# A mixture-of-experts block on one core: latent keys and values computed as a pair in TensorE's row halves, and a new order of small work on VectorE and ScalarE

## The edit

The normalised latents are written twice, side by side, so that their transpose fills 128 rows: two copies of the 64 latent channels. Keys, swapped keys and values are then computed with one operand in rows 0 to 63 and one in rows 64 to 127. The `v` turn moves from slot 4 of the next step to slot 5, beside `k`. The `gate_t` turn moves from slot 5 to slot 0 of the next step. VectorE's `choose` moves from slot 2, behind the latent statistics and the query products, to slot 1 behind the maxima; the query products move behind the maxima of slot 2. ScalarE's copy `upper` of the queries moves from slot 3 to slot 4, and POOL's `rotate` and `lower` each by a slot. A fourth buffer holds values.

```diff
-VA_BUFS = 3
+VA_BUFS = 4
-TURNS = {0: (("out_t", -2), ("max_t", 0)), 1: (("wo", -2), ("un_t", 3), ("gate", -3)),
-         2: (("latent", 3), ("q", 3)), 3: (("rank", -3),), 4: (("latent_t", 3), ("v", 2)),
-         5: (("k", 3), ("head_t", -1), ("gate_t", -2))}
+TURNS = {0: (("out_t", -2), ("gate_t", -3), ("max_t", 0)), 1: (("wo", -2), ("gate", -3), ("un_t", 3)),
+         2: (("latent", 3), ("q", 3)), 3: (("rank", -3),), 4: (("latent_t", 3),),
+         5: (("k", 3), ("v", 3), ("head_t", -1))}
...
-        latn = sb("latn", [P, KT, LAT])
-        latT = sb("latT", [LAT, 2, SEQ])
+        latn = sb("latn", [P, KT, 2, LAT])
+        latT = sb("latT", [2 * LAT, SEQ])
...
 # POOL
                     if s == 2 and ok(i + 3):
                         latent_factors(i + 3)
+                    if s == 3 and ok(i + 3):
                         rotate(i + 3, 0)
-                    if s == 3 and ok(i + 3):
+                    if s == 4 and ok(i + 3):
                         lower(i + 3, 0)
...
 # ACT
+            def take_values(b):
+                act.wait_ge(S.taken["k"], n(b))
+                act.wait_ge(S.ov_full[1], n(b - VA_BUFS))
+                ...
+                for k, kind in enumerate("kv"):
+                    ins = act.activation(blocks[:, k * HH:(k + 1) * HH, 0:3:2, 0:MD],
+                                         misc[kind][:, SEQ:SEQ + D].rearrange("p (a c x) -> p a c x", c=2, x=MD), ACT.Copy)
+                ins.then_inc(S.taken["v"], 1)
...
-                    if s == 3 and ok(i + 3):
+                    if s == 4 and ok(i + 3):
                         upper(i + 3, 0)
                     if s == 4 and ok(i + 3):
-                        act.wait_ge(S.turn["v"], n(i + 1))
-                        act.wait_ge(S.turn["k"], n(i + 1))
-                        copy_out("latent_t", i + 3, latT[:, (i + 3) % 2, :], misc["latent_t"][0:LAT, 0:SEQ], ACT.Identity,
+                        act.wait_ge(S.turn["k"], n(i + 2))
+                        copy_out("latent_t", i + 3, latT[:, :], misc["latent_t"][:, 0:SEQ], ACT.Identity,
                                  scale=T.ln_g[:, 0:1], bias=T.ln_b[:, 0:1])
...
+                    if s == 5 and ok(i + 3):
+                        take_values(i + 3)
...
 # DVE
                     if s == 2 and ok(i + 3):
                         latent_stats(i + 3)
-                        rotary_products("q", 0, i + 3)
-                    if s == 2 and ok(i - 3):
-                        choose(i - 3)
...
                     if ok(i + 1):
                         maxima(i + 1, s)
+                    if s == 1 and ok(i - 3):
+                        choose(i - 3)
+                    if s == 2 and ok(i + 3):
+                        rotary_products("q", 0, i + 3)
...
 # PE
+            def keys_and_values(b):
+                free_bank("k", b)
+                free_bank("v", b)
+                pe.wait_ge(S.taken["latent_t"], n(b))
+                sides = [(misc["k"], slice(0, LAT)), (misc["v"], slice(LAT, 2 * LAT))]
+                for bank, half in sides:
+                    pe.matmul(bank[:, 0:SEQ], T.wuk[half, :], latT[half, :], start=True, stop=True)
+                for k, (bank, half) in enumerate(sides):
+                    ins = pe.matmul(bank[:, SEQ:SEQ + D], latT[half, k * P:(k + 1) * P], T.wuv[half, :],
+                                    start=True, stop=True)
+                ins.then_inc(S.turn["k"], 1)
```

More of the change, by code:

```diff
@@ L62 @@
 LATENT_WEIGHTS = {"wdkv": LAT, "wq": P, "wq_swap": P, "wo": D, "cos": SEQ, "sin": SEQ, "norm1": 1}
-LATENT_ROWS = {"wuk": P, "wuk_swap": P, "wuv": D, "ln_g": 1, "ln_b": 1}
+LATENT_ROWS = {"wuk": P, "wuv": D, "ln_g": 1, "ln_b": 1}
 WEIGHTS = {"norm2": 1, "gate": NE, "awq": AH * AD, "awk": P, "awv": AD, "awo": PAIRS * D, "norm_w": 1, "norm_b": 1}
@@ L174 @@
 BANK = {"out_t": 0, "max_t": 1, "wo": 2, "un_t": 0, "gate": 1, "latent": 2, "q": 0, "rank": 1, "latent_t": 2, "v": 0,
-        "k": 1, "head_t": 2, "gate_t": 0}
+        "k": 1, "head_t": 2, "gate_t": 2}
 SCORE_SLOTS = {0: (-1, 4), 1: (-1, 5), 2: (0, 0), 3: (0, 1), 4: (0, 2), 5: (0, 3)}
@@ L217, in __init__ @@
         self.un = sem("mla_un")
-        self.turn = {k: sem(f"mla_{k}_ready") for k, _ in TURN_ORDER}
+        self.turn = {k: sem(f"mla_{k}_ready") for k, _ in TURN_ORDER if k != "v"}
         self.taken = {k: sem(f"mla_{k}_taken") for k, _ in TURN_ORDER}
@@ L529, in norm_latents @@
                 for k in range(KT):
-                    ins = act.activation(latn[:, k, :], lat[:, k, :], ACT.Identity, scale=lrs[:, k:k + 1],
-                                         bias=lshift[:, k:k + 1])
+                    ins = act.activation(latn[:, k, :, :], lat[:, k, :].unsqueeze(1).to_broadcast([P, 2, LAT]),
+                                         ACT.Identity, scale=lrs[:, k:k + 1], bias=lshift[:, k:k + 1])
                 ins.then_inc(S.latn, 1)
+            def take_values(b):
+                act.wait_ge(S.taken["k"], n(b))
+                act.wait_ge(S.ov_full[1], n(b - VA_BUFS))
+                if L and b == 0:
+                    act.wait_ge(L.zeroed, 3)
+                blocks = va[b % VA_BUFS][:, :].rearrange("p (a c x) -> p a c x", c=3, x=VW)
+                for k, kind in enumerate("kv"):
+                    ins = act.activation(blocks[:, k * HH:(k + 1) * HH, 0:3:2, 0:MD],
+                                         misc[kind][:, SEQ:SEQ + D].rearrange("p (a c x) -> p a c x", c=2, x=MD), ACT.Copy)
+                ins.then_inc(S.taken["v"], 1)
             def squares(b):
@@ L569, in _ @@
                         norm_sums(i - 2)
[L570 to L574, removed]
                     if s == 0 and ok(i - 2):
@@ L577, in _ @@
                         copy_out("out_t", i - 2, onT[:, :], misc["out_t"][:, 0:SEQ])
+                    if s == 0 and ok(i - 3):
+                        if L and i == 3:
+                            act.wait_ge(L.rest, 2 * 16)
+                        act.wait_ge(S.turn["gate"], n(i - 4))
+                        copy_out("gate_t", i - 3, xgT[:, :], misc["gate_t"][:, 0:SEQ], scale=T.norm2[:, 0:1])
                     if s in VALUE_SLOTS and ok(i + VALUE_SLOTS[s][0]):
@@ L649, in rotary_products @@
             def rotary_products(kind, which, b):
+                swapped = misc["v"][:, 0:SEQ] if kind == "k" else misc["q"][:, SEQ:2 * SEQ]
                 dve.wait_ge(S.turn[kind], n(b))
@@ L652, in rotary_products @@
                 dve.tensor_tensor(t_cos[:, which, :], misc[kind][:, 0:SEQ], T.cos[:, :], ALU.mult)
-                dve.tensor_tensor(t_sin[:, which, :], misc[kind][:, SEQ:2 * SEQ], T.sin[:, :], ALU.mult)\
+                dve.tensor_tensor(t_sin[:, which, :], swapped, T.sin[:, :], ALU.mult)\
                     .then_inc(S.taken[kind], 1)
@@ L745, in _ @@
                         latent_stats(i + 3)
-                        rotary_products("q", 0, i + 3)
-                    if s == 2 and ok(i - 3):
-                        if L and i == 3:
-                            dve.wait_ge(L.rest, 2 * 16)
-                        choose(i - 3)
                     if s == 3 and ok(i + 4):
@@ L758, in _, with free_bank @@
                         maxima(i + 1, s)
+                    if s == 1 and ok(i - 3):
+                        if L and i == 3:
+                            dve.wait_ge(L.rest, 2 * 16)
+                        choose(i - 3)
+                    if s == 2 and ok(i + 3):
+                        rotary_products("q", 0, i + 3)
         @block.tensor
         def _(pe):
+            def free_bank(kind, b):
+                prev = before(kind, b)
+                if prev and prev[0] == "k":
+                    pe.wait_ge(S.taken["v"], n(prev[1]))
+                elif prev:
+                    pe.wait_ge(S.taken[prev[0]], n(prev[1]))
+            def keys_and_values(b):
[9 more added lines that the diff above has]
+                ins.then_inc(S.turn["k"], 1)
             def turn(kind, b):
-                prev = before(kind, b)
-                if prev:
-                    pe.wait_ge(S.taken[prev[0]], n(prev[1]))
+                free_bank(kind, b)
                 bank = misc[kind]
@@ L783, in turn @@
                     for k in range(KT):
[L784 to L793, removed]
+                        ins = pe.transpose(bank[:, k * P:(k + 1) * P], latn[:, k, :, :].rearrange("p a c -> p (a c)"),
+                                           T.ident[:, :])
                 elif kind == "gate_t":
@@ L837, in turn, with run_turn @@
                 ins.then_inc(S.turn[kind], 1)
+            def run_turn(kind, b):
+                if kind == "k":
+                    keys_and_values(b)
+                else:
+                    turn(kind, b)
             def shifted_scores(b, v):
@@ L920, in _ @@
                             value_products(i + VALUE_SLOTS[s][0], VALUE_SLOTS[s][1])
-                        if ok(i + off):
+                        if kind != "v" and ok(i + off):
                             if i <= 0:
```

(14 more changed lines are left out.)

## The computation

```python
def mla_attention(x, Wq, Wdkv, Wuk, Wuv, Wo, ln_g, ln_b):   # 16 heads of 8
    q = x @ Wq.T                                # split into heads
    latent = layernorm(x @ Wdkv.T, ln_g, ln_b)  # 64 wide
    k = latent @ Wuk.T
    v = latent @ Wuv.T
    q, k = apply_rope(q), apply_rope(k)
    scores = q k^T / sqrt(8), causal
    return (softmax(scores) @ v) @ Wo.T
x = x + mla_attention(rmsnorm(x), ...)
x = x + moe(rmsnorm(x), ...)       # argmax of x @ gate_w.T + gate_b picks the expert
...
x = x + 0.5 * ffn(layernorm(x)); x = x + mqa(layernorm(x)); x = x + 0.5 * ffn(layernorm(x))
```

## Where the time went without the edit

| | |
|---|---|
| median of 3 runs | 1144.93 us (1141.14 to 1151.34) |
| the profiled execution | 1143.27 us, its span 1141.5 us |
| PE matmul busy | 1091.4 us (96%) |
| DVE busy | 794.7 us (70%) |
| ACT busy | 682.2 us (60%) |
| POOL busy | 636.1 us (56%) |
| chain that ended last, by engine | PE 72%, DVE 13%, issue 6%, ACT 4% |
| from 178 to 244 us (inside the first latent attention, 66 us) | PE 65.09, DVE 56.46, ACT 47.25, POOL 58.89 us busy, PEclk 1.00 |

### Profiler output for the unedited kernel

The page is one execution under the profiler, slowest core; times in us unless marked ns, Lnnn a source line. Parts: engine busy times, 40 slices in busy tenths (PEclk is TensorE's granted clock), DMA queues, the critical chain, the costliest instruction groups (busy, mean ns, idle before and its releaser), DMA issues.

```text
span 1141.5 us, 28746 instructions
## 1 busy us (share of the span) xinstructions
PE 1091.4 (96%) x9615; PEld 744.4 (65%) x9615; DVE 794.7 (70%) x2362; ACT 682.2 (60%) x1893; POOL 636.1 (56%) x1206
## 2 busy tenths in 40 slices
PE   8999999999999998999999999999999999999995
PEld 4566677676557755777777776556676767655774
DVE  3778888887434437888888887367888888743443
ACT  4257777776612216888888888126777777661221
POOL 6568988986625550122222222557898898662554
PEclk9989999999999999999999999999999999999998
DMA  5433553342055621000000000042343234206461
GB/s 158 104 106 96 162 155 77 91 106 69 31 218 176 216 78 45 1 2 0 0 1 0 0 2 1 20 93 48 70 106 101 75 90 106 70 30 218 145 231 63
DMA packets 54156, 95.91 MB, mean 84 GB/s; under 512 B 5966, under 2 KB 38170, under 8 KB 54032
## 3 DMA queue, kind: packets, MB, share of 16 engines
q1 hardware_dynamic: 47120, 77.27, 24.8%
q0 software_dynamic: 6912, 17.06, 4.0%
HBM read 36.23 MB, written 25.03 MB: 54 GB/s over the span
## 4 chain that ended last, share of the span: by engine, by line
PE 72%; DVE 13%; issue 6%; ACT 4%; POOL 2%; DMA 2%; SPq 0%; ACTq 0%; DVEq 0%; POOLq 0%
PE mla_mxp L875 6%; PE moe_yp L1220 6%; PE moe_hp L1211 6%; PE mla_ov L897 6%; DVE mla_mx L672 6%; PE mqa_ptp L1631 6%; PE mla_mxp L863 5%; PE mla_st L906 4%; PE mqa_ov L1646 4%; PE mla_st L851 4%; PE mqa_s L1615 3%; PE mla_misc L788 3%; PE mqa_misc L1671 3%; ACT mqa_pr L1444 2%; PE mla_mxp L906 2%
## 5 line engine op out<-in xcount | busy, mean ns | idle before, releaser
L511 ACT ACTIVATE mla_pr<-mla_st 128x512 f32<-128x512 f32 x384 | 208.2, 594 | 123.4 <-PE mla_st L851 123.1
L672 DVE TENSOR_REDUCE mla_mx<-mla_mxp 128x2 f32<-128x512 f32 (+1 forms) x384 | 246.4, 682 | 44.3 <-PE mla_mxp L875 40.4
L439 POOL TENSOR_SCALAR_AFFINE_SELECT mla_pr<-mla_pr 128x256 f32<-128x256 f32 (+1 forms) x384 | 179.5, 486 | 59.7 <-ACT mla_pr L511 54.3
L1444 ACT ACTIVATE mqa_pr<-mqa_s,mqa_nmax 128x256 f32<-128x256 f32 x256 | 118.2, 484 | 0.6
L863 PE MATMUL mla_mxp<-neg,ident_bf 128*128 128x256 bf16 (+1 forms) x384 | 100.6, 313 | 15.6 <-DVE mla_mx L672 14.4
L875 PE MATMUL mla_mxp<-stack 60*128 60x256 f32 (+1 forms) x1024 | 107.5, 309 | 0.0
L875 PEld LDWEIGHTS mla_mxp<-stack 60*128 60x128 f32 x1024 | 72.0, 187 | 44.9 <-issue 34.7
L1147 DVE TENSOR_SCALAR moe_h<-moe_hp,moe_w 128x512 f32<-128x512 f32 x44 | 32.9, 748 | 98.1 <-PE moe_hp L1211 98.1
L1451 ACT ACTIVATE mqa_pt<-mqa_ptp 128x512 f32<-128x512 f32 x128 | 78.1, 610 | 36.8 <-PE mqa_ptp L1631 35.7
L897 PE MATMUL mla_ov<-mla_pr,va 128*32 128x256 f32 (+1 forms) x2048 | 97.8, 332 | 1.8 <-POOL mla_pr L439 1.7
L851 PE MATMUL mla_st<-stack 62*128 62x256 f32 (+1 forms) x1024 | 92.4, 279 | 1.5 <-ACT mla_pr L511 1.5
(11 more groups left out here) (203 smaller groups left out, 2354.0 us busy)
## 6 DMA issues: line engine op xcount, KB each, us to landing
stack<-mla_parts SPq DMA_DIRECT2D x128, 256.0 KB, 4.5
moe_rows<-sorted_rows SPq DMA_DIRECT2D x20, 784.0 KB, 4.5
moe_w<-in_experts SPq DMA_DIRECT2D x22, 578.0 KB, 5.9
sorted_rows<-spare SPq DMA_DIRECT2D x8, 784.0 KB, 3.9
X<-middle SPq DMA_DIRECT2D x3, 512.0 KB, 6.3
moe_rows<-sorted_rows SPq DMA_DIRECT2D x2, 528.0 KB, 4.4
sorted_rows<-mla_rows,mla_pos POOLq DMA_INDIRECT x64, 2.7
middle<-moe_o,moe_ids POOLq DMA_INDIRECT x44, 2.8
```

Source lines behind the costliest of these rows:

```text
L439: ins = pool.affine_select(out=view, in_=view, compare_op=ALU.is_ge, fill=0.0, base=0, pattern=[[0, heads], [1, P]], channel_multiplier=-1)
L511: act.activation(pr[:, 2 * v + half, :], st[half][:, :], ACT.Exp, scale=MSCALE)\
L672: dve.tensor_reduce(mx[b % 2][:, t, half * HH + h:half * HH + h + heads], heads_of(mxp[half], v), AX.X, ALU.max, negate=True).then_inc(S.m ...
L1444: ins = act.activation(pr[:, h % PR4, t, :], sp_[p % 2][m][:, t * SEQ:(t + 1) * SEQ], ACT.Exp, bias=nmax[:, h, t:t + 1], accum_out=sums[:, ...
```

## A guess before measuring

TensorE's work and whatever delays its inputs were taken to bound each step, after VectorE's maxima of slots 1 to 2. Keys and values 0.53 us later, turn 0.2 shorter: 0.33 us per step, 10 us in all, so 1153 us (1126 to 1172).

## Timing with the edit

Slower: a run takes 5.0% more time than it did.

The changed kernel takes 1202.91 us (median of 4 runs, 1197.58 to 1206.8) against 1145.26 us for the kernel before: a ratio of 1.050, 95% interval 1.043 to 1.056, or 58 us slower. The profiled execution has a span of 1203.9 us and a mean granted TensorE clock of 0.955, where the kernel before had 0.992.

A forecast was written before the change was run, and what follows sets the result against it.

The forecast's parts named there:

- the first mechanism, late latents: VectorE's choice, 1.16 us, ahead of the latent statistics: factors at about 187.1, not 185.99, so keys and values start later.
- The latents' scaling starts 0.9 us later: Scaling of the latents, begun at 186.25 us before, comes 0.9 us later because their factors wait behind the expert choice.
- The 0.3 us that ScalarE was to win back: ScalarE, between latents' scaling and transposed copy: about 0.3 us of the delay regained, as the queries' copy moves behind.
- Keys and values start 0.53 us later: TensorE, slot 5: transposed latents ready near 190.85, so keys and values start near 190.95 us, not 190.42.
- 0.90 us estimated from the paired plain scores: TensorE's keys and values turns together: 0.90 us, 0.9 us less per step, 29 us over 32 steps.
- TensorE as the only path to the longer step: TensorE's slot 5: start 0.53 us later, turn 0.2 shorter, net 0.33 us longer per step, 10 us in all.
- The gate transpose only changes its place: TensorE's moved gate transpose: only its place changes; no time of its own was given.
- Of the saving only 0.2 us is kept: TensorE waits in slot 5 with the values' freed time; only 0.2 us stays, both turns against the keys' alone.
- the query products' move gives little: VectorE, query products taken from before slot 2's maxima: little gain, as they still precede slot 3's maxima; no size given.
- The prediction's strongest other way: ScalarE and GpSimd have more slack, latents arrive in time, TensorE keeps some 0.6 of 0.9 us: 1126 us; over 1% faster: 0.26.

## Afterwards

### Why the prediction was wrong

The prediction said 1153 us, 1126 to 1172, slower by some 10 us; measured were 1202.91 us, slower by 58. The side and the first mechanism, late latents, were right. The size of that mechanism was not, a second path that carries the same delay was missing, and so was the clock.

**The main cause.** VectorE's expert choice stands ahead of the latent statistics, so the latents' factors, which GpSimd computes, come 1.39 us later in the step. Behind them GpSimd has a fixed order of work, almost without a gap, up to the masks that the next value products need; these end 1.53 us later, and TensorE, which had 0.25 us to spare, starts the value products 1.28 us later. That is the longer step, 17.85 in place of 16.56 us. Besides, TensorE waits twice a step for the latents themselves, which come late through ScalarE. With the choice alone put back behind the statistics the changed kernel took 1160.71 us, 42 of the 58 us less, and its step 16.95 us; with the choice alone moved forward in the old kernel, nothing else changed, it took 1174.28 us against 1144.59 and its step about 17.7.

The places in a step given here and below are counted from one copy of ScalarE that comes once a step, and are medians of the steps at full clock.

**"The latents' scaling starts 0.9 us later": mis-sized.** It was 1.12 us. The prediction carried the choice at its old 1.16 us; in its new place it took 1.50 us, because one of its tiny operations took 0.51 us beside a mask on GpSimd. The 0.3 us that ScalarE was to win back came (1.12 late at the scaling, 0.85 at the transposed copy).

**"Keys and values start 0.53 us later": mis-sized.** TensorE reached them 0.86 us later, at 12.04 us in place of 11.18. The turn itself was well sized: 0.90 us estimated from the paired plain scores, 0.93 measured. So the next turn came 0.68 us late, not 0.33. This path alone makes a step of 17.24 us, as the changed kernel showed with GpSimd's low part of the queries moved behind the masks.

**TensorE as the only path to the longer step: the step that failed.** The prediction added TensorE's delay in slot 5 and its shorter turn to 0.33 us, and so took the value products of slot 0 to start as soon as TensorE was free. It saw that the factors come 1.1 us later, but followed them to ScalarE and TensorE only, never along GpSimd. There the delay ran through to the masks, which came 0.52 us after TensorE was ready: 1.29 us longer per step, not 0.33. The order of the small work added to it. The copy of the queries moved behind other work on ScalarE, and GpSimd's low part waits for it: with the choice put back, that wait was 0.38 us and the masks still ended 0.62 us late, a step of 16.95 us. With all the small work in its old order and only the pairing and the moved turns left, the kernel took 1144.18 us and the step 16.4. An order that neither kernel has, the choice put back and the low part behind the masks, gave 1143.87 us and 16.33.

**"The gate transpose only changes its place": borne out.** It is in the kernel that took 1144.18 us, whose step is no longer than the old one.

**The clock was left out.** The sum was made at full clock. In the changed kernel the granted clock fell to 0.50 for some us in many steps, behind stretches in which TensorE was busy 1.11 and 1.32 us of 2, and its mean was 0.955. With throwaway matmuls in the three waits and no wait shortened the kernel took 1181.33 us at clock 0.995: 22 of the 58 us are the clock. The Trainium skill, "TensorE: Matmul & The Clock Gate", section "What's actually happening", says that a monitor sets the array's clock by how busy it has been and knows two states. The half clock behind the thin stretches, gone once they were filled, agrees; but stretches as thin (1.10 and 1.32 us of 2) left it at 1.00 in another step.

**"Of the saving only 0.2 us is kept", "the query products' move gives little": borne out, but the first for another reason.** With the pairing and the gate transpose's move but the old order of the small work, the kernel took 1144.18 us, ratio 1.000 (0.997 to 1.004), and the step shrank by 0.1 of the 0.9 us that TensorE no longer worked. TensorE's wait for VectorE's maxima grew from 14.4 to 30.2 us instead. In that kernel VectorE's maxima hold TensorE, not the latents. The prediction's strongest other way, 1126 us with 0.6 us per step kept, was nowhere near: with the choice put back and the low part behind the masks the step was 16.33 us, 0.23 less than the old one. The query products stood in their new place in that kernel too, and cost it nothing.

What stays open: why the clock fell in some steps and not in others with the same waits. The 42 and the 22 us overlap, since putting the choice back also brought the clock back (0.990), so they are not shares of one sum. What ScalarE's copy, the rotation and the low part each cost in their new slots was not tried one by one.

### What to carry to other kernels

Where every engine has a fixed order, price a moved piece by all that stands behind it, and follow each late result along every engine that takes it, not only to the busiest: here the delay of one 1.2 us piece on VectorE ran through 8 us of GpSimd's order to a mask. An engine with some slack over the whole kernel can have none in the stretch that counts: GpSimd was 56% busy over the kernel before. Taking work off the busiest engine gives nothing by itself when another engine sets when it may go on; and if that leaves TensorE thin, its clock can fall and cost more than half as much as the waits do (22 and 36 us here). Filling the waits with throwaway matmuls is a clean way to measure the clock's share.

### What the runs showed of the hardware

One of VectorE's smallest operations took three times as long beside a mask on GpSimd. The product of two 128x8 tensors in the choice, before and after (ns min, median, max):

```profile
L703 DVE TENSOR_TENSOR mla_order<-mla_eq,rank x32: 166/168/516, 102.4 to 1034.6; 128x8 f32<-128x8 f32 x32
```

```profile
L709 DVE TENSOR_TENSOR mla_order<-mla_eq,rank x32: 166/510/517, 102.6 to 1096.7; 128x8 f32<-128x8 f32 x32
```

In the new place it started at 193.62 us, during the second of GpSimd's two mask instructions, and ended at 194.13, just behind it (194.10). The comparison before it, of two such tensors too, began at 193.42, about 0.1 us before the first mask instruction ended, and took its usual 0.17 us. The Trainium skill, "SBUF — State Buffer", section "Who interferes with whom", says that a VectorE instruction with two SBUF inputs contends with a GpSimd instruction that reads SBUF. The long product agrees; the comparison, which met only the end of a mask, shows nothing of it.

A granted clock of 0.50 came behind gaps of under 1 us each (0.58, 0.31 and 0.68 us, from 217.9 to 221.4 us), and the same gaps left it at 1.00 in another step (0.58, 0.31 and 0.68 us, from 179.7 to 183.2 us). With the choice put back, TensorE's waits of 0.2 to 1.0 us left it at 1.00 from 115 to 290 us.
